# Stores of gathered x rows 4 dense slots apart from pair 22 on instead of 3.5 from pair 24 on, and the order check's sum two slots later

## The chip, the cores and the metric

The kernel runs on one core of a Trainium2 chip. Its time is the device time of one execution in microseconds. Three runs of the kernel before took 3002.48, 3004.16 and 3008.34 us; the median, 3004.16, is what the changed kernel is measured against.

## The reference

A graph of 50,000 nodes with 128 features each, and 12,500 edges, sorted by `dst` in the inputs. A Chebyshev network of five layers, a residual with a layer norm, a GIN network of three layers, and a residual with a layer norm again:

```python
def _cheb_layer(h, src, dst, dinv, W, b):
    hn = h * dinv[:, None]
    agg = jax.ops.segment_sum(hn[src], dst, num_segments=N_NODES)
    x1 = -(agg * dinv[:, None])
    return jnp.concatenate([h, x1], axis=-1) @ W + b
...
h = jnp.tanh(_cheb_layer(x, src, dst, dinv, W1, b1))
for _ in range(3):
    h = jnp.tanh(_cheb_layer(h, src, dst, dinv, W2, b2))
return _cheb_layer(h, src, dst, dinv, W3, b3)
...
for i in range(N_LAYERS):
    e = edge_attr @ Wl[i] + bl[i]
    msg = jax.nn.relu(h[src] + e)
    agg = jax.ops.segment_sum(msg, dst, num_segments=n)
    h = ((1.0 + 0.0) * h + agg) @ W[i] + b[i]
    h = jnp.where(h >= 0, h, NEG_SLOPE * h)
...
x = _layernorm(x + _L0_gnn_ref(x, src, dst, ...), axis=-1)
x = _layernorm(x + _L1_gnn_ref(x, edge_index, edge_attr_2, ...), axis=-1)
```

Only nodes that an edge points to get an aggregate; for all others both networks are a chain of dense layers.

## The kernel before

**Two kinds of work.** The dense work treats all nodes as if no edge pointed to them: 49 pairs of two halves (`q` 0 and 1) of 512 nodes each. For pair `k` the first network has five layers, and each layer and half is a dense slot: slot `at` of pair `k` is layer `at // 2`, half `at % 2`. I count slots through, so that slot 226 is pair 22, slot 6. A second network's pair (`gin`) runs beside the first one's later pairs, some 1.58 dense slots for each of its ten slots, and reads back what the first stored in `y_tab`. The sparse work redoes the nodes with edges in 25 blocks of 512 edges, from pair 34 on.

**Order.** `whole_plan` writes one list of pieces. Each engine runs through that list and takes the pieces it has a part in, in that order; the engines meet only in semaphores. Nothing is reordered later, so an instruction that waits holds up all that stands behind it on its engine.

**Preparation.** During the first 34 pairs the plan also holds the pieces `prep`, by pair and slot. `check` (pair 0) loads the edges' `dst` twice, the second one shifted by one. `flag` compares both on VectorE (`violations`, line 1556), sums them on TensorE (line 1039) and turns the sum into a flag on ScalarE (lines 1262 and 1265). At `sort` (pair 1, slot 6) VectorE, SyncE and GpSimd read that flag and sort the edges if it isn't zero; here they are sorted. `runs` then finds equal neighbours in 25 chunks, and `columns` (pair 6) has GpSimd issue 100 indirect stores and 200 indirect gathers on `node_tab`.

**Gathers of x.** Then GpSimd collects, for each of 25 blocks of edges, the x rows of source and destination: 8 gathers (line 927) into `new_rows[c % 2]`. SyncE stores each block to `src_dst_x` (line 772):

```python
if what == "gather_x":
    pool.wait_ge(keep_done, CHUNKS)
    wait(pool, src_dst_out[c % 2], 16 * (c // 2))
...
if what == "store_x":
    sp.wait_ge(src_dst_in[c % 2], 16 * 2 * ST * (c // 2 + 1))
    sp.dma_start(slot_rows(c, src_dst_x, 0), new_rows[c % 2][:, :, :]).then_inc(src_dst_out[c % 2], 16)
```

GpSimd has nothing but preparation in these pairs, so the slot of a `gather_x` says nothing to it; it waits for the store of two blocks earlier, since there are two buffers. SyncE also issues the loads of x (`x_t`, line 673), the stores of y (`y_tab`, line 783), the loads of `y_in` for the second network (line 794) and its output (`out_x`, line 800), in the plan's order. `gin_slot` puts `load_y` for the next pair at its slot 8, and TensorE's turn of that `y_in` (line 1051) is the next pair's slot 0.

Of the kernel before, what the change touches and what calls it, by code (L numbers as in the profile page):

```python
# [56 lines left out]

FIRST = 34
EARLY = 20
PREP_COLUMNS, PREP_X = 6, 23  # L60

COUPLED = PAIRS - 14

# [14 lines left out]
def dense_slot(k, l, q):  # L78

    at = 2 * l + q  # L80
    out = [("load_x", k + 1)] if at == 2 else []
    out.append(("dense", k, l, q))
    if k and at == 2:
        out.append(("norm1", k - 1))
    if at in (6, 7):
        out.append(("split_x", k + 1, at - 6))
    return out


def dense_turn(k, l, q):  # L90


    at = 2 * l + q
    if at in (0, 1) and 0 < k <= FIRST - 1:
        return [("turn_z", k - 1, at)]
    if at == 9 and k >= FIRST - 1:
        return [("turn_z", k, 0)]
    if at == 0 and k >= FIRST:
        return [("turn_z", k - 1, 1)]
    return []  # L100


def gin_slot(k, at):

    out = [("gin", k, at // 2, at % 2)]
    if at == 9 and k + 1 == EARLY:
        out.append(("norm2", k))
    if k not in (0, EARLY) and at == 0:
        out.append(("norm2", k - 1))
    if k < EARLY - 1 and at == 8:  # L110
        out.append(("load_y", k + 1))
    if EARLY <= k and at == 2:
        out.append(("load_y", k + 2))
    return out


def couple_slot(k, at):

    sub, at = divmod(at, 4)
    out = [("gin", k + at // 2, sub, at % 2)]  # L120
    if (sub, at) == (0, 0):
        out.append(("norm2", k - 1 if k == COUPLED else k - 2))
    if sub == 3 and at in (0, 2) and k + 2 < PAIRS:
        out.append(("load_y", k + 2 + at // 2))
    if (sub, at) == (4, 3) and k + 2 == PAIRS:
        out.append(("norm2", k))
    return out
# [24 lines left out]
def sparse_parts(phases):  # L152


    for ph in phases:
        for part in (gin_steps if ph in GIN else chebyshev_steps)(ph):
            inside = any(p[0] in ("in", "mm", "back") and p[2] in range(BLOCKS) for p in part)
            drain = any(p[0] == "back" and p[2] >= BLOCKS - DRAIN for p in part) or not any(
                p[0] in ("in", "mm", "back") and p[2] < BLOCKS - DRAIN for p in part)
            yield [p for p in part if 0 <= p[2] < BLOCKS], (GAP if not inside else DRAINED if drain else SLOTS)[ph]  # L160


def spread(parts, slots):

    parts = list(parts)
    share = len(slots) / sum(w for _, w in parts)
    plan, at, due = [], 0, 0.0
    for i, (slot, turn) in enumerate(slots):
        plan += slot + turn
        while at < len(parts) and (due <= i or i == len(slots) - 1):  # L170
            plan += parts[at][0]
            due += parts[at][1] * share
            at += 1
    return plan
# [8 lines left out]
def together(k):  # L183

    if k < COUPLED:
        return [k]
    k -= (k - COUPLED) % 2
    return [k, k + 1]
# [68 lines left out]

def whole_plan():

    prep = {(0, 1): ["check"], (1, 0): ["flag"], (1, 6): ["sort"]}  # L260
    for c in range(CHUNKS):
        prep.setdefault(divmod(20 + 3 * c // 2, 10), []).append(("runs", c))
    prep.setdefault((PREP_COLUMNS - 1, 9), []).append("rows")
    prep[PREP_COLUMNS, 1] = ["cast"]
    prep[PREP_COLUMNS, 4] = ["columns"]
    prep[PREP_COLUMNS + 1, 4], prep[PREP_COLUMNS + 2, 4], prep[PREP_COLUMNS + 3, 4] = ["attr"], ["split_attr"], ["store_attr"]
    for b in range(BLOCKS):
        prep.setdefault(divmod(10 * PREP_X + 7 * b // 2, 10), []).append(("gather_x", b))
        prep.setdefault(divmod(10 * PREP_X + 7 * b // 2 + 12, 10), []).append(("store_x", b))
    plan = [("split_x", 0, 0), ("split_x", 0, 1), ("prep", "weights")]  # L270
    done = 0
    for k in range(FIRST):
        for at in range(10):
            plan += dense_slot(k, at // 2, at % 2)
            for what in prep.pop((k, at), []):
                plan.append(("prep", *what) if isinstance(what, tuple) else ("prep", what))
            if (k, at) == (1, 9):
                plan.append(("load_y", 0))
            while done < 10 * EARLY and 10 * k + at >= 23 + done * (10 * FIRST - 24) / (10 * EARLY):
                plan += gin_slot(*divmod(done, 10))  # L280
                done += 1
            plan += dense_turn(k, at // 2, at % 2)
    plan.append(("prep", "coefficients"))
    assert not prep and done == 10 * EARLY
    slots = [(dense_slot(k, at // 2, at % 2), dense_turn(k, at // 2, at % 2))
             for k in range(FIRST, PAIRS) for at in range(10)]
    plan += spread(sparse_parts(HIDDEN), slots)
    last = PAIRS - 1
    plan += [("turn_z", last, 1), ("norm1", last), ("load_y", EARLY), ("load_y", EARLY + 1)]
    plan += spread(sparse_parts((L5, G1, G2)), [(gin_slot(k, at), []) for k in range(EARLY, COUPLED) for at in range(10)])  # L290
    slots = [(couple_slot(k, at), []) for k in range(COUPLED, PAIRS, 2) for at in range(20)]
    plan += spread(sparse_parts((G3,)), slots[:-TAIL_SLOTS])
    for slot, _ in slots[-TAIL_SLOTS:]:
        plan += slot
    plan = with_norms(plan) + [("out_done", k) for k in together(last)]

    return plan + [("scatter", b) for b in range(BLOCKS)]
# [16 lines left out]
def gnn_kernel(nc, x, x_turned, src, dst, attr_t, w1, b1, w2, b2, w3, b3, wl, bl, wg, bg, out):  # L314
# [5 lines left out]
    with ctx:  # L320
# [325 lines left out]
        def low_count(k, l, q):  # L646
            before = len(SPLIT_FIRST) * min(k, FIRST) + len(SPLIT_LATER) * max(k - FIRST, 0)
            return 2 * before + 2 * split_layers(k).index(l) + q + 1

        plan = whole_plan()  # L650

        def run(**steps):
# [379 lines left out]
        def _(pe):  # L1032
# [1 line left out]
            pe.wait_ge(weights_split, 1)  # L1034

            def prep(what, c=None):
                if what == "flag":
                    pe.wait_ge(violations_made, 1)
                    pe.matmul(pb[0:1, 0:SR], column_of_ones[:COLS, :], violations[:, :],
                              start=True, stop=True).then_inc(violations_summed, 1)  # L1040
                if what == "columns":
                    pe.wait_ge(rows_cast, 1)
                    pe.wait_ge(flag_made, 1)
                    for i in range(4):
                        last = pe.transpose(pb[:, i * COLS:(i + 1) * COLS], rows_f[:, i, :],
                                            ident[:COLS, :COLS])
                    last.then_inc(cols_t, 1)
# [168 lines left out]
            def come_in(ph, b):  # L1216
# [34 lines left out]
                turn(pb, scaled[q][:, :, D:2 * D], ST, SR).then_inc(turned, 1)  # L1251

            run(prep=prep, dense=dense, turn_z=turn_z, gin=gin, mm=mm_block, back=back, **{"in": come_in})

        @block.scalar
        def _(act):
            act.wait_ge(w1_in, 32)

            def prep(what, c=None):
                if what == "flag":  # L1260
                    act.wait_ge(violations_summed, 1)
                    act.activation(flag_row[:, :], pb[0:1, 0:SR], ACT.Copy,
                                   accum_out=flag_f[:, :]).then_inc(flag_summed, 1)
                    act.wait_ge(flag_summed, 1)
                    act.activation(flag_i[:, :], flag_f[:, :], ACT.Copy).then_inc(flag_made, 1)
                if what == "columns":
                    act.wait_ge(cols_t, 1)
                    act.activation(cols_f[:, :, :].rearrange("p a b -> p (a b)"), pb[:, 0:4 * COLS],
                                   ACT.Copy).then_inc(cols_done, 1)
# [169 lines left out]
            def scale_rows(ph, b):  # L1439
# [5 lines left out]
                last.then_inc(rows_scaled, 1)  # L1445

            run(prep=prep, turn_z=turn_z, dense=dense, gin=gin, scale=scale, state_split=state_split,
                agg_split=agg_split, new=new_block, rows=rows_block, scale_rows=scale_rows, attr=attr_round, scale_out=scale_out,
                **{"in": come_in})
# [394 lines left out]
```

## Time and profile before

| | |
|---|---|
| median of three runs | 3004.16 us |
| profiled execution | 3007.28 us |
| its span in the trace | 3005.2 us |
| TensorE busy | 2732.9 us (91%) |
| ScalarE busy | 2047.8 us (68%) |
| VectorE busy | 1980.1 us (66%) |
| GpSimd busy | 1394.7 us (46%) |
| mean granted TensorE clock | 0.962 |

The span is the part of the execution that the trace covers; 2.1 us lie around it. Busy shares are means over stages that are bound by different things, so the rows below are read by stretch: the order check lies in the first 45 us, the preparation ends near 1000 us. In the profile's names PE is TensorE, DVE VectorE, ACT ScalarE, POOL GpSimd and SP SyncE. Buffer numbers are left out of the names.

### The profile page before, as it was taken

Reading aid. Unit: us, or ns where it says so; the run is one execution under the profiler, and the core shown is the slowest. Engines: PE = TensorE matmul, PEld = TensorE weight load, DVE = VectorE, ACT = ScalarE, POOL = GpSimd, SP = SyncE. Lnnn points to the kernel's source line nnn. Section 1 sums busy time; section 2 is a strip of 40 time slices with the busy share of each in tenths; the row PEclk is TensorE's granted clock in tenths of the full one; section 3 lists DMA queues with packets and bytes.
Section 4 is the critical chain, followed back from the end, with each engine's and each line's share of the span. In section 5 each row is a group of like instructions: output and inputs, shape, how many; then the busy total and the mean of one; then the engine's idle time right before and its main releaser. Section 6 shows DMA issues by size and latency. Waiting matters only on the chain. (4 is left out here: it accounts for less than half of the span.)

```text
span 3005.2 us, 38382 instructions
## 1 busy us (share of the span) xinstructions
PE 2732.9 (91%) x11730; PEld 1888.9 (63%) x11730; DVE 1980.1 (66%) x5036; ACT 2047.8 (68%) x3525; POOL 1394.7 (46%) x1339
## 2 busy tenths in 40 slices
PE   7789999999998999999999999999888798998773
PEld 5557777777766665667777776777544465554431
DVE  4787787777766743356656665666588565667764
ACT  5457777767765677667767775677466787786765
POOL 0005777772777200044315342444353663757676
PEclk9899999999999999999999999999999899999886
DMA  2233222223454355456655665666676687896442
GB/s 67 78 84 73 61 62 70 54 61 101 141 157 146 108 182 203 169 169 226 221 173 188 214 217 161 195 211 203 204 243 207 187 262 217 262 288 189 144 140 96
DMA packets 462536, 483.55 MB, mean 161 GB/s; under 512 B 45564, under 2 KB 378641, under 8 KB 462330
## 3 DMA queue, kind: packets, MB, share of 16 engines
q1 hardware_dynamic: 414332, 388.95, 41.1%
q0 software_dynamic: 48000, 92.14, 11.0%
q8 instruction: 96, 1.57, 0.2%
q14 instruction: 108, 0.88, 0.1%
HBM read 251.34 MB, written 229.80 MB: 160 GB/s over the span
## 5 line engine op out<-in xcount | busy, mean ns | idle before, releaser
L927 POOL DMA_INDIRECT got<-h_tab,h_idx x400 | 412.2, 1031 | 885.9 <-DMA h_tab<-new_rows 427.0
L1290 ACT ACTIVATE h_t<-mm,b_s 128x512 f32<-128x512 f32 x784 | 494.3, 683 | 320.9 <-PE mm L1061 320.6
L1732 DVE TENSOR_TENSOR low<-h_t,high 128x1024 fp32r<-128x1024 f32 x264 | 321.9, 1220 | 297.0 <-ACT high L1294 296.6
L1061 PE MATMUL mm<-high,w_hi 128*128 128x512 f32 (+1 forms) x1056 | 452.5, 429 | 1.3 <-ACT high L1294 1.3
L1061 PE MATMUL mm<-high,w_lo 128*128 128x512 f32 (+1 forms) x1056 | 415.1, 393 | 0.0
L1061 PE MATMUL mm<-low,w_hi 128*128 128x512 f32 (+1 forms) x1056 | 287.1, 394 | 15.4 <-DVE low L1732 15.3
L1061 PE MATMUL mm<-h_t,w_s 128*128 128x512 f32 (+1 forms) x632 | 291.4, 596 | 0.0
L1294 ACT ACTIVATE high<-h_t 128x1024 fp32r<-128x1024 f32 x264 | 279.6, 1059 | 8.4
L927 POOL DMA_INDIRECT got<-g_tab,g_idx x200 | 216.3, 1081 | 143.8 <-DMA g_tab<-new_rows 69.6
L1761 DVE TENSOR_TENSOR_SCAN agg<-keep,agg,pa 128x512 f32<-128x512 bf16 x125 | 159.7, 1277 | 140.3 <-PE pb L1051 140.2
L1741 DVE SCALAR_TENSOR_TENSOR y_t<-y_t 128x512 f32<-128x512 f32 x252 | 172.9, 686 | 113.2 <-ACT y_t L1307 112.5
L1061 PEld LDWEIGHTS mm<-low,w_hi 128*128 128x128 f32 x1056 | 197.9, 189 | 62.8 <-DVE low L1732 20.9
L1061 PEld LDWEIGHTS mm<-high,w_hi 128*128 128x128 f32 x1056 | 200.7, 190 | 55.9 <-issue 16.7
L1061 PEld LDWEIGHTS mm<-high,w_lo 128*128 128x128 f32 x1056 | 200.8, 190 | 51.0 <-issue 15.1
L932 POOL DMA_INDIRECT node_tab<-scatter_val,scatter_idx x100 | 111.1, 1111 | 255.8 <-DVE src_idx L1590 225.6
L1341 ACT ACTIVATE scaled<-got,coef 128x256 f32<-128x256 f32 (+1 forms) x500 | 201.9, 484 | 21.6 <-DMA got<-h_tab,h_idx 21.6
L1363 ACT ACTIVATE agg_hi<-agg 128x1024 fp32r<-128x1024 f32 x75 | 79.4, 1059 | 167.9 <-DVE agg L1761 167.9
L1061 PEld LDWEIGHTS mm<-h_t,w_s 128*128 128x128 f32 x632 | 116.5, 193 | 113.8 <-issue 108.7
L1061 PE MATMUL mm<-y_t,wg_s 128*128 128x512 f32 x264 | 144.2, 645 | 26.7 <-DVE y_t L1741 19.5
L1773 DVE TENSOR_TENSOR state_lo<-state,state_hi 128x1024 fp32r<-128x1024 f32 x75 | 91.8, 1224 | 102.8 <-ACT state_hi L1355 102.8
L927 POOL DMA_INDIRECT got<-y_tab,y_idx x100 | 105.8, 1058 | 93.9 <-DMA y_tab<-new_rows 39.4
L1761 DVE TENSOR_TENSOR_SCAN agg<-keep,agg,scaled 128x512 f32<-128x512 bf16 x75 | 96.0, 1281 | 77.5 <-ACT scaled L1326 77.0
(239 smaller groups left out, 6473.5 us busy)
## 6 DMA issues: line engine op xcount, KB each, us to landing
state_x<-new SPq DMA_DIRECT2D x100, 512.0 KB, 5.0
h_tab<-new_rows SPq DMA_DIRECT2D x100, 512.0 KB, 5.9
state<-state_x SPq DMA_DIRECT2D x100, 512.0 KB
g_tab<-new_rows SPq DMA_DIRECT2D x100, 256.0 KB, 3.9
x_t<-in_x_turned SPq DMA_DIRECT2D x97, 256.0 KB, 4.2
y_in<-y_tab SPq DMA_DIRECT2D x69, 256.0 KB, 4.4
out_x<-y_in SPq DMA_DIRECT2D x69, 256.0 KB, 2.7
y_tab<-z_rows SPq DMA_DIRECT2D x65, 256.0 KB, 2.8
```

Of the source, the lines that this page charges most:

```text
L927: pool.indirect_dma_start(out=to, out_offset=None, in_=table, in_offset=bass.IndirectOffsetOnAxis(ap=index, axis=0)).then_inc(done, 16)
L932: pool.indirect_dma_start(out=table, in_=of, in_offset=None, out_offset=bass.IndirectOffsetOnAxis(ap=index, axis=0)).then_inc(done, 16)
L1061: last = pe.matmul(to[:, 0:cols], w, m, start=begin and i == 0, stop=end and i == len(weights) - 1)
L1290: last = act.activation(h_t[q][:, i, 0:c], mm[q][i][:, 0:c], ACT.Tanh, bias=bias[:, i:i + 1])
L1294: last = act.activation(high[q][:, :, 0:c], h_t[q][:, :, 0:c], ACT.Copy)
L1341: last = act.activation(scaled[q][:, j, 0:width], got[q][:, j, 0:width], ACT.Copy, scale=coef[:, t:t + 1])
L1363: act.activation(agg_hi[q][:, :, :], agg[q][:, :, :], ACT.Copy).then_inc(agg_high, 1)
L1732: dve.tensor_tensor(out=low[q][:, :, 0:c], in0=h_t[q][:, :, 0:c], in1=high[q][:, :, 0:c].bitcast(f32), op=ALU.subtract).then_inc(h_low, 1)
L1741: dve.scalar_tensor_tensor(out=tile, in0=tile, scalar=SLOPE, in1=tile, op0=ALU.mult, op1=ALU.max).then_inc(g_ready, 1)
L1761: last = dve.tensor_tensor_scan(agg[q][:, i, :], keep[:, SB * b:SB * (b + 1)], msg[q] if ph in GIN else bank[:, :], agg[1 - q][:, i, SB - ...
L1773: dve.tensor_tensor(out=state_lo[q][:, :, :], in0=state[q][:, :, :], in1=state_hi[q][:, :, :].bitcast(f32), op=ALU.subtract).then_inc(stat ...
```

## The change

The table of the preparation is changed in two ways. The pieces `gather_x` and `store_x` start at pair 21 instead of 23 and come every 4 slots instead of every 3.5, the store 12 slots after its gathers as before: gathers at slots 210 to 306, stores at 222 to 318 (before: 230 to 314 and 242 to 326). And the order check is split: VectorE compares at slot 0 of pair 1 as before (`flag`); the sum on TensorE and the flag on ScalarE have a piece of their own, `flag_sum`, two slots later.

```diff
@@ -57,7 +57,7 @@
 
 FIRST = 34
 EARLY = 20
-PREP_COLUMNS, PREP_X = 6, 23
+PREP_COLUMNS, PREP_X = 6, 21
 
 COUPLED = PAIRS - 14
 
@@ -257,7 +257,7 @@
 
 def whole_plan():
 
-    prep = {(0, 1): ["check"], (1, 0): ["flag"], (1, 6): ["sort"]}
+    prep = {(0, 1): ["check"], (1, 0): ["flag"], (1, 2): ["flag_sum"], (1, 6): ["sort"]}
     for c in range(CHUNKS):
         prep.setdefault(divmod(20 + 3 * c // 2, 10), []).append(("runs", c))
     prep.setdefault((PREP_COLUMNS - 1, 9), []).append("rows")
@@ -265,8 +265,8 @@
     prep[PREP_COLUMNS, 4] = ["columns"]
     prep[PREP_COLUMNS + 1, 4], prep[PREP_COLUMNS + 2, 4], prep[PREP_COLUMNS + 3, 4] = ["attr"], ["split_attr"], ["store_attr"]
     for b in range(BLOCKS):
-        prep.setdefault(divmod(10 * PREP_X + 7 * b // 2, 10), []).append(("gather_x", b))
-        prep.setdefault(divmod(10 * PREP_X + 7 * b // 2 + 12, 10), []).append(("store_x", b))
+        prep.setdefault(divmod(10 * PREP_X + 4 * b, 10), []).append(("gather_x", b))
+        prep.setdefault(divmod(10 * PREP_X + 4 * b + 12, 10), []).append(("store_x", b))
     plan = [("split_x", 0, 0), ("split_x", 0, 1), ("prep", "weights")]
     done = 0
     for k in range(FIRST):
@@ -1034,7 +1034,7 @@
             pe.wait_ge(weights_split, 1)
 
             def prep(what, c=None):
-                if what == "flag":
+                if what == "flag_sum":
                     pe.wait_ge(violations_made, 1)
                     pe.matmul(pb[0:1, 0:SR], column_of_ones[:COLS, :], violations[:, :],
                               start=True, stop=True).then_inc(violations_summed, 1)
@@ -1257,7 +1257,7 @@
             act.wait_ge(w1_in, 32)
 
             def prep(what, c=None):
-                if what == "flag":
+                if what == "flag_sum":
                     act.wait_ge(violations_summed, 1)
                     act.activation(flag_row[:, :], pb[0:1, 0:SR], ACT.Copy,
                                    accum_out=flag_f[:, :]).then_inc(flag_summed, 1)
```

On TensorE, in pair 1, the sum of the order check (line 1039) stands behind the x products of half 0 in the kernel before, ahead of the turn of pair 0's z:

```order
L1061 MATMUL mm<-x_hi,w_lo 128x512
L1061 MATMUL mm<-x_lo,w_hi 128x512
L1039 MATMUL pb<-violations,column_of_ones 1x128
L1056 MATMUL pa<-ident,z_t 128x128 x4
L1061 MATMUL mm<-x_hi,w_hi 128x512
L1061 MATMUL mm<-x_hi,w_lo 128x512
```

In the changed kernel that turn follows the products directly.

And this is where the sum stands now on TensorE, behind the `low` products of layer 1, half 0:

```order
L1061 MATMUL mm<-high,w_lo 128x512
L1061 MATMUL mm<-high,w_hi 128x512
L1061 MATMUL mm<-high,w_lo 128x512
L1061 MATMUL mm<-low,w_hi 128x512 x4
L1039 MATMUL pb<-violations,column_of_ones 1x128
```

It moved past two turns, six x products and the twelve products of layer 1, half 0. On ScalarE its two activations move past two emptyings of `pa`, two tanh steps and their `high`.

On SyncE, from pair 22 on, the kernel before has no store of x rows (`src_dst_x`) until the last of these rows:

```order
L783 DMA y_tab<-new 128x4x128 x2
L783 DMA y_tab<-z_rows 128x4x128 x2
L673 DMA x_t<-in_x_turned 128x512 x2
L800 DMA out_x<-y_in 128x4x128 x2
L794 DMA y_in<-y_tab 128x4x128 x2
L673 DMA x_t<-in_x_turned 128x512 x2
L783 DMA y_tab<-new 128x4x128 x2
L800 DMA out_x<-y_in 128x4x128 x2
L673 DMA x_t<-in_x_turned 128x512 x2
L783 DMA y_tab<-z_rows 128x4x128 x2
L772 DMA src_dst_x<-new_rows 128x4x256
```

The same stretch of SyncE in the changed kernel starts with the same x load:

```order
L783 DMA y_tab<-z_rows 128x4x128 x2
L673 DMA x_t<-in_x_turned 128x512 x2
L772 DMA src_dst_x<-new_rows 128x4x256
L800 DMA out_x<-y_in 128x4x128 x2
L772 DMA src_dst_x<-new_rows 128x4x256
L794 DMA y_in<-y_tab 128x4x128 x2
L772 DMA src_dst_x<-new_rows 128x4x256
L673 DMA x_t<-in_x_turned 128x512 x2
L783 DMA y_tab<-new 128x4x128 x2
```

Three stores of x rows now stand among the loads of pairs 22 and 23, one of them directly ahead of a `y_in` load.

Further on, in pairs 26 and 27, SyncE had a store of x rows directly ahead of the `y_in` load of slot 273:

```order
L783 DMA y_tab<-z_rows 128x4x128 x2
L772 DMA src_dst_x<-new_rows 128x4x256 x3
L800 DMA out_x<-y_in 128x4x128 x2
L673 DMA x_t<-in_x_turned 128x512 x2
L783 DMA y_tab<-new 128x4x128 x2
L772 DMA src_dst_x<-new_rows 128x4x256
L794 DMA y_in<-y_tab 128x4x128 x2
L772 DMA src_dst_x<-new_rows 128x4x256 x2
```

Now the stores ahead of that load stand before `out_x`, the x load and the y store:

```order
L783 DMA y_tab<-z_rows 128x4x128 x2
L772 DMA src_dst_x<-new_rows 128x4x256 x3
L800 DMA out_x<-y_in 128x4x128 x2
L673 DMA x_t<-in_x_turned 128x512 x2
L783 DMA y_tab<-new 128x4x128 x2
L794 DMA y_in<-y_tab 128x4x128 x2
L772 DMA src_dst_x<-new_rows 128x4x256 x2
```

The store that stood directly ahead of the `y_in` load comes after it. GpSimd's and VectorE's own rows are the same in both kernels.

## Rows read from the trace of the kernel before

**Rows 1.** TensorE's waits, 30 to 260 us: in total, times, longest

```profile
PE pb L1039 <- DVE violations L1556: 4.2, 1, 4.2
```

**Rows 2.** Timeline of TensorE: start us, us, engine, line, [idle before <- releaser]

```profile
36.35 0.40 PE L1061 MATMUL mm<-x_lo,w_hi 128*128 128x512 f32 x1
40.98 0.46 PE L1039 MATMUL pb<-violations,column_of_ones 100*1 100x128 f32 x2 [4.23 <-DVE violations L1556]
...
42.71 0.63 PE L1061 MATMUL mm<-x_hi,w_lo 128*128 128x512 f32 x1
...
45.07 0.48 PE L1061 MATMUL mm<-high,w_hi 128*128 128x512 f32 x1
```

**Rows 3.** Timeline of ScalarE at the same place

```profile
38.08 1.06 ACT L1294 ACTIVATE high<-h_t 128x1024 fp32r<-128x1024 f32 x1
...
42.52 0.60 ACT L1276 ACTIVATE z_rows<-pa 128x512 f32<-128x512 f32 x1 [0.45 <-PE pa L1056]
...
48.13 1.27 ACT L1290 ACTIVATE h_t<-mm,b_s 128x512 f32<-128x512 f32 x2 [0.36 <-PE mm L1061]
```

**Rows 4.** Timeline of VectorE at the same place

```profile
39.17 1.23 DVE L1732 TENSOR_TENSOR low<-h_t,high 128x1024 fp32r<-128x1024 f32 x1 [3.02 <-ACT high L1294]
```

**Rows 5.** TensorE's waits, 680 to 1010 us

```profile
PE pc L1051 <- DMA y_in<-y_tab: 15.5, 2, 8.5
```

**Rows 6.** Waits of SyncE's queue, 680 to 1010 us

```profile
SPq L772 <- DMA new_rows<-in_x,x_dst_idx: 180.3, 22, 14.3
```

**Rows 7.** Timeline of SyncE's queue, pairs 22 to 27

```profile
683.58 1.47 SPq L673 DMA_DIRECT2D x_t<-in_x_turned  x2
...
742.56 15.35 SPq L772 DMA_DIRECT2D src_dst_x<-new_rows  x2
...
837.08 0.36 SPq L772 DMA_DIRECT2D src_dst_x<-new_rows  x1
837.53 1.32 SPq L794 DMA_DIRECT2D y_in<-y_tab  x2
```

**Rows 8.** Timeline of TensorE at its two waits

```profile
841.24 1.11 PE L1051 MATMUL pc<-ident,y_in 128*128 128x128 f32 x4 [7.01 <-DMA y_in<-y_tab]
...
941.52 0.69 PE L1051 MATMUL pc<-ident,y_in 128*128 128x128 f32 x2 [8.47 <-DMA y_in<-y_tab]
```

**Rows 9.** Timeline of VectorE: z of pairs 23 and 26

```profile
727.61 0.74 DVE L1727 SCALAR_TENSOR_TENSOR z_t<-mm,b_s,x_t 128x512 f32<-128x512 f32 x1
...
811.75 0.74 DVE L1727 SCALAR_TENSOR_TENSOR z_t<-mm,b_s,x_t 128x512 f32<-128x512 f32 x1
```

**Rows 10.** Timeline of GpSimd, gathers of x rows

```profile
696.35 1.05 POOL L927 DMA_INDIRECT new_rows<-in_x,x_dst_idx  x1 [0.30 <-issue]
745.67 0.94 POOL L927 DMA_INDIRECT new_rows<-in_x,src_idx  x1 [48.27 <-DMA src_dst_x<-new_rows]
...
755.00 0.95 POOL L927 DMA_INDIRECT new_rows<-in_x,x_dst_idx  x1 [0.30 <-issue]
...
999.88 1.18 POOL L927 DMA_INDIRECT new_rows<-in_x,x_dst_idx  x1 [0.30 <-issue]
```

**Rows 11.** GpSimd alone by windows: length, busy us (instructions), clock, DMA share, GB/s

```profile
745.00:1001.00 256.00, 197.80 (x184) 0.96 0.51 148
```

**Rows 12.** TensorE alone by windows

```profile
728.00:812.00 84.00, 83.89 (x355) 1.00 0.49 144
812.00:879.00 67.00, 59.99 (x237) 0.92 0.51 149
...
905.00:974.00 69.00, 60.53 (x239) 0.93 0.50 148
```

**Rows 13.** Timeline of TensorE: the turns of `y_in` that need two loads

```profile
701.22 0.60 PE L1051 MATMUL pc<-ident,y_in 128*128 128x128 f32 x4
...
746.32 0.60 PE L1051 MATMUL pc<-ident,y_in 128*128 128x128 f32 x4
```

**Rows 14.** Timeline of TensorE after a short wait

```profile
97.53 1.20 PE L1061 MATMUL mm<-low,w_hi 128*128 128x512 f32 x4 [2.55 <-DVE low L1732]
```

## The prediction

> **What bounds the kernel now.** I read the page first (TensorE busy 91% of the span, so what counts is what TensorE waits for), then TensorE's own waits in the two stretches that the change touches, then the timelines of the engines it waited for.
>
> *Start.* In the first 260 us TensorE has one wait that belongs to the order check: 4.2 us for VectorE's comparison [rows 1]. The timeline shows it: the last of the six x products of pair 1, half 0 starts at 36.35, and nothing runs until the sum at 40.98 [rows 2]. ScalarE had finished tanh and `high` by 39.14 [rows 3]. VectorE needed that `high` for `low` (39.17 to 40.40) and only then compared [rows 4]. So an in-order engine stands before an instruction that isn't needed yet, while x products and turns of half 1, whose inputs are there, stand behind it.
>
> *Pairs 22 to 33.* TensorE waits only twice, 15.5 us in all, both times for a load of `y_in` [rows 5]. SyncE, which issues those loads, waits 22 times and 180.3 us for gathers of x rows before `store_x` [rows 6]. So the chain is GpSimd's gathers, then a store of x rows on SyncE, then the `y_in` load that stands behind it, then TensorE. In the timeline, the store of block 9 goes out at 837.08, the load at 837.53, TensorE's turn runs at 841.24 after 7.01 idle [rows 7, 8]; once more at 941.52 after 8.47 [rows 8].
>
> Why at these two places: the plan puts stores 3.5 dense slots apart from slot 242 (pair 24, slot 2) on, and `load_y` at slots 242, 257, 273, 289, 305, 321. A store stands in the same slot ahead of the load at 273 and 305 (and at 242, where the gathers had long been done); at 257, 289 and 321 the last store is 1 to 2 slots earlier. A dense slot lasts 2.80 us: z of pair 23 at 727.61, of pair 26 at 811.75, 84.1 us for 30 slots [rows 9]. So the plan asks for a block each 3.5 x 2.80 = 9.8 us. GpSimd makes one in 11.1 us: from 745.67 to 1001.1 it issued 184 gathers, 23 blocks of 8, practically without a wait for a store [rows 10, 11]. The stores fall behind by 1.3 us a block, until TensorE stands still.
>
> **What these stalls cost.** Their idle time is 15.5 us [rows 5]. The granted clock is 0.92 over 812 to 879 and 0.93 over 905 to 974, against 1.00 in the stretch before them [rows 12]. A mean of c between the full level (2.4 GHz) and half of it (1.2) means that 2(1-c) of the stretch ran at half speed, and half of that is lost: 0.08 x 67 + 0.07 x 69 = 10.2 us, if TensorE had worked all that time. It was idle for part of it, so I take half, 5.1. Sum 20.6 us. From above: 355 products in 84 us make 4.23 a us, so stretches of 67 and 69 us with 237 and 239 products lack 10.9 and 12.5 us [rows 12], 23.4 together. From below: the idle time alone, 15.5. I take 20.6, which lies between them and is built from the causes.
>
> **The change part by part.**
>
> *Sum two slots later.* The same instructions, moved on TensorE and ScalarE alone. TensorE: turn at 36.7, six x products of half 1 (about 0.24 us apart at full clock, 84 us over 355 [rows 12]), to about 38.7. Then it waits for ScalarE to empty `pa`, which follows `high`: 39.14 + 0.60 = 39.7 [rows 3], one microsecond of idle. The second turn brings it to about 40.05, and the first `high` product of layer 1 starts there instead of at 45.07 [rows 2]: 5.0 us. `high` (39.14) and `low` (40.40) are there in time [rows 3, 4]. Tanh of layer 1 then starts 5.0 us before 48.13, and ScalarE is free for it [rows 3]. What is late next: ScalarE carries the flag (from the sum's end at about 41.4 to 42.52 - 0.45 = 42.07, some 0.65 us) later, between activations that leave it 0.36 us idle [rows 3]; I charge 0.3. Gain 4.7. The clock drop after the wait (0.63 us products at 42.71 [rows 2]) lies inside the 5.0. Bounds: nothing, if the branch on the flag (slot 6 of pair 1, on VectorE, SyncE and GpSimd) or the chunk loads behind it absorbed it, since the flag now comes at about 46 instead of 42, and 5.0, if ScalarE hides the flag. The branch stands four slots behind the new place of the sum, so the flag should be there. All that follows is tied to this pipeline, so I let the 4.7 stand to the end.
>
> *Gathers and stores.* GpSimd's own order is the same: `gather_x` waits for no dense slot, only for the store two blocks back. So really the stores move: 222, 226, ..., 318 instead of 242, 245, 249, ..., 326. Blocks 0 and 1 were gathered by 697.4, and GpSimd then sat 48.27 us [rows 10]; now it goes on. Stores ask for a block each 4 x 2.80 = 11.2 us, GpSimd needs 11.1: the backlog no longer grows. It isn't zero: SyncE reaches store 0 at about 685.1, behind the x load of 683.58 [rows 7], while its gathers land at 688. What queues behind the waiting store on SyncE are `out_x`, `y_in`, x loads and y stores. Block by block:
> - Landing: the last gather of block 2 ends 755.00 + 0.95 = 755.95, and its store is issued at 742.56 + 15.35 - 0.36 = 757.55, 1.6 us later [rows 7, 10]. Block 1 ends at 697.40, so store 1 (slot 226) goes at 699.0, and the `y_in` load stands in that same slot. Store to turn took 841.24 - 837.08 = 4.2 us [rows 7, 8], so `y_in` is there at 703.2. TensorE wants it at 701.22 [rows 13]: a new stall of 1.9 us.
> - Block 5 (slot 242, again with a load): 697.4 + 4 x 11.1 + 1.6 + 4.2 = 747.6, wanted at 746.32 + 1.9 = 748.2 [rows 13]. With GpSimd 0.3 us a block slower it is 748.8. I take 2.2 us for both together.
> - The other loads, at 257, 273, 289, 305, 321, now have their last store 3 slots (8.4 us) ahead. Backlog is under 9 us and a load has some 5 us to spare (its slot is 3.2 slots, 8.8 us, ahead of its use, and 841.24 - 837.53 = 3.7 of them it needs), so nothing ends late there. x loads, used a whole pair later, neither.
> - Clock: a wait of 2.55 us at 97.53 left the next products at full speed [rows 14], so 2.2 us costs nothing more.
>
> The trace has a gather end at 755.95 and its store 1.6 us later [rows 7, 10]. The Trainium skill (DMA: Bandwidth & Descriptors, Anatomy of one DMA) gives such a transfer about 2.0 us fixed plus bytes over 436 GB/s, for 64 KB an estimate of 2.15 us; counted from the end of the gather's row the first new stall would be 2.4 instead of 1.9, and the sum 0.5 smaller.
>
> GpSimd's gathers average 1.39 us from start to start [rows 10, 11], though a quick one takes 0.95 + 0.30 [rows 10]. The Trainium skill (SBUF — State Buffer, Who interferes with whom) says that VectorE's casts and tensor_scalar in a two-port mode and GpSimd's work lock each other out of a shared port; VectorE's work per pair is unchanged, so by it the 11.1 holds in pairs 22 to 24 too. With no such lock a block would take 8 x 1.25 = 10.0 us there, block 5 would be early, and the 2.2 would be 1.9.
>
> **Sum.** -4.7 - 20.6 + 2.2 = -23.1. The profiled execution took 3007.3 (span 3005.2), 3.1 above the median of 3004.2; 2984.2 / 3007.3 = 0.9923, so 2981.
>
> **Rivals.**
> - *B, the early stores cost more.* If block 1 or 5 lands 2 us later, both loads at 226 and 242 stall 4 us or more, and the clock falls each time as after the 4.2 us wait [rows 2]: 2 x (4 + 2.5) = 13 instead of 2.2 (2.5 is half of the 5.1 above). 2992. For it: the margin at 242 is 0.6 us. Against: no traffic was added. 0.15.
> - *C, only the middle is gained.* The 4.7 us vanishes in the VectorE and chunk chain of pairs 2 to 6. 2986. 0.10.
> - *D, the stalls stay.* The gathers are not tied to slots, and y_in loads that were late for another reason (a y store, a VectorE step) stay late: only the start is gained, 2999.5. Against: store and load are 0.45 us apart [rows 7]. 0.09.
> - *E, slower: GpSimd's pace becomes TensorE's.* From pair 22 on there is no reserve of two finished blocks. If a block takes P us, TensorE loses 24 x (P - 11.2), less some 4 us of room (5 + 8.4 - 9), plus 2.2 and about 5 for the clock. That outweighs the 25.3 gained from P = 12.1 (1.52 us a gather) on. At 1.60 (P = 12.8) it is 24 x 1.6 - 4 + 7 = 41, so 3020. For it: 1.25 us gathers average 1.39, so some take far longer. Against: it is the mean of 184, and the last of them took 1.18 [rows 10]. 0.08.
>
> The likeliest, both gains, 0.58, with its own range of 2976 to 2987 (23.4 + 4.7 with no new stall is 28.1; 15.5 + 4.7 - 2.5 is 17.7). With B and C inside, the range is 2975 to 2994. Faster by over 0.2% (6 us, what a measurement of this kernel can tell): A, B, C, 0.83. Within: D, 0.09. Slower: E, 0.08.
>
> **What would show it.** TensorE's wait for `violations` gone, and `high` products of pair 1 at 40; the sum behind `low` of half 0. Gathers without the 48 us gap, ending near 950. SyncE's wait for gathers still large. TensorE's waits for `y_in` 1 to 3 us, near 697 and at most one more near 742. Clock 1.00 from pair 22 to 33. Wrong if `y_in` waits over 3 us remain, if a block takes over 12 us, or if the 4.7 is gone before 245.

## The result, and the profile after

The changed kernel takes 2981.03 us (median of 5 runs, 2977.31 to 2987.55), the kernel before 3003.09 on the same chip (5 runs, 3000.88 to 3008.34). The ratio is 0.9923, 95% interval 0.9912 to 0.9935, so it is faster by 0.65 to 0.88%. Predicted were 2981, 2975 to 2994. The profiled execution took 2977.3 us, 3.7 below that median, which the reader should keep in mind below.

The page's head of the changed kernel: span, busy times, and the clock by 40 slices.

```profile
span 2975.2 us, 38382 instructions
...
PE 2717.7 (91%) x11730; PEld 1880.6 (63%) x11730; DVE 1981.0 (67%) x5036; ACT 2048.8 (69%) x3525; POOL 1398.4 (47%) x1339
...
PEclk9899999999999999999999999999999999999887
```

The number of instructions is what it was. The wait for `violations` [rows 1] isn't in the list of TensorE's waits from 30 to 260 us any more. What is left are waits that the change didn't aim at. The two for `low` and for `y_in` (us in total, times, longest), first in the changed kernel:

```profile
PE mm L1061 <- DVE low L1732: 13.6, 8, 3.9
PE pc L1051 <- DMA y_in<-y_tab: 9.1, 2, 5.9
```

and in the kernel before, which had both of them too:

```profile
PE mm L1061 <- DVE low L1732: 14.9, 8, 3.9
PE pc L1051 <- DMA y_in<-y_tab: 6.9, 2, 4.0
```

The timeline of TensorE at the place of [rows 2]:

```profile
36.27 0.39 PE L1061 MATMUL mm<-x_lo,w_hi 128*128 128x512 f32 x1
...
39.69 0.63 PE L1056 MATMUL pa<-ident,z_t 128*128 128x128 f32 x4 [1.19 <-ACT z_rows L1276]
40.07 0.48 PE L1061 MATMUL mm<-high,w_hi 128*128 128x512 f32 x1
...
42.00 1.07 PE L1061 MATMUL mm<-low,w_hi 128*128 128x512 f32 x4
43.00 0.38 PE L1039 MATMUL pb<-violations,column_of_ones 100*1 100x128 f32 x2
```

The first `high` product starts at 40.07 instead of 45.07. The four `low` products take 1.07 us, full speed. The sum runs at 43.00 with nothing in brackets: VectorE's comparison had long been done. ScalarE carries the flag between activations of layer 1, as the answer to [rows 3]:

```profile
44.40 1.06 ACT L1294 ACTIVATE high<-h_t 128x1024 fp32r<-128x1024 f32 x1
45.37 0.25 ACT L1262 ACTIVATE flag_row<-pb 1x128 f32<-1x128 f32 x1
```

In pairs 22 to 33, TensorE's only wait for a load [rows 5], and the wait of SyncE's queue for gathers [rows 6], are now:

```profile
PE pc L1051 <- DMA y_in<-y_tab: 1.3, 1, 1.3
```

```profile
SPq L772 <- DMA new_rows<-in_x,x_dst_idx: 172.4, 25, 12.0
```

SyncE waits as long as before, and TensorE hardly at all. A long wait in a queue says only that the queue has little else to do; what matters is who needs what stands behind it. The timeline of SyncE's queue and of TensorE at the two places that the prediction named:

```profile
691.46 0.37 SPq L772 DMA_DIRECT2D src_dst_x<-new_rows  x1
691.92 1.34 SPq L794 DMA_DIRECT2D y_in<-y_tab  x2
...
739.42 0.36 SPq L772 DMA_DIRECT2D src_dst_x<-new_rows  x1
739.88 1.30 SPq L794 DMA_DIRECT2D y_in<-y_tab  x2
```

```profile
696.82 0.66 PE L1051 MATMUL pc<-ident,y_in 128*128 128x128 f32 x4
...
743.45 0.66 PE L1051 MATMUL pc<-ident,y_in 128*128 128x128 f32 x4 [1.32 <-DMA y_in<-y_tab]
```

The load at slot 226 is issued at 691.92 and its turn follows 4.9 us later; the one at slot 242 costs 1.3 us. Over the whole stretch the granted clock is 1.00; TensorE alone by windows (length, busy us and count, clock, DMA share, GB/s), first of the changed kernel, then of the one before:

```profile
660.00:1000.00 340.00, 338.41 (x1417) 1.00 0.46 138
```

```profile
660.00:1000.00 340.00, 324.41 (x1343) 0.97 0.45 132
```

**Where the time went, pair by pair.** VectorE's first `z_t` row of each pair is a clock for the dense work. This table gives, in us, how much later (+) or earlier (-) it starts than in the profile of the kernel before. I read it for every kernel that ran.

```
pair (before at)   0 (33.68)  1 (65.44)  5 (222.25)  21 (670.97)  26 (811.75)  31 (973.55)  38 (1336.38)  span
changed              -0.08      -4.60      -4.67       -4.71        -2.80        -23.28        -27.03    2975.2
changed, again       -0.08      -4.59      -2.87       -2.92        -1.45        -21.91        -25.46    2972.8
changed, third       -0.02      -4.52      -3.53       -3.60        -3.60        -24.08        -24.27    2981.5
e1 sum alone         +0.98      -3.57      -2.30       -2.31        -2.33         -2.52         -2.64    2999.1
e2 stores alone      +1.17      +1.03      +1.52       +1.46        +3.63        -16.86        -16.38    2985.6
e3 start 23, 4       +0.48      -3.78      -3.44       -3.49        -3.51        -23.99        -24.02    2981.2
e4 start 21, 3.5     +1.04      -3.46      -2.42       -2.40       +12.62         +5.81         +4.09    3006.8
e5 start 22, 4       +1.19      -3.31      -2.68       -2.70        -2.70        -23.18        -22.83    2978.9
e6 chunk 0 early     +0.14      -4.38      -8.61       -8.67        -8.65        -29.13        -28.14    2971.0
e6 again             +0.66      -3.85      -8.78       -8.87        -8.89        -29.35        -30.94    2974.5
e7 nine gathers      +0.06      -4.44      -3.69       -3.76        +6.37         -3.38         +3.32    3005.0
e8 load ahead        +0.01      +0.07      -0.09       -0.11        -0.11         -0.05         -0.04    3001.7
```

Executions start up to 1.2 us apart (column of pair 0), so I read differences along a row. The span of the kernel before is 3005.2.

### The profile page after: what moved, and what is told of

Same layout as the page of the kernel before. It is cut to its first block and busy times, and to the rows that moved or that the text cites. A ratio compares the mean times of both kernels' runs of the same rounds, so it can differ in the third digit from the quotient of the medians.

```text
span 2975.2 us, 38382 instructions
## 1 busy us (share of the span) xinstructions
PE 2717.7 (91%) x11730; PEld 1880.6 (63%) x11730; DVE 1981.0 (67%) x5036; ACT 2048.8 (69%) x3525; POOL 1398.4 (47%) x1339
```

## The experiments

Three theories stood after the result. **Spacing:** stores asked for every 11.2 us instead of 9.8 keep up with GpSimd's 11.1, and nothing else is needed. **Head start:** blocks finished two pairs earlier are what spares TensorE. **Shared slot:** a store that stands directly ahead of a `y_in` load is what delays the load, and a plan in which they don't meet would do.

### The two parts apart

e1 is the changed kernel with the old stores, e2 the kernel before with the new ones:

```diff
 e1, against the changed kernel
-PREP_COLUMNS, PREP_X = 6, 21
+PREP_COLUMNS, PREP_X = 6, 23
-        prep.setdefault(divmod(10 * PREP_X + 4 * b, 10), []).append(("gather_x", b))
-        prep.setdefault(divmod(10 * PREP_X + 4 * b + 12, 10), []).append(("store_x", b))
+        prep.setdefault(divmod(10 * PREP_X + 7 * b // 2, 10), []).append(("gather_x", b))
+        prep.setdefault(divmod(10 * PREP_X + 7 * b // 2 + 12, 10), []).append(("store_x", b))
 e2, against the changed kernel
-    prep = {(0, 1): ["check"], (1, 0): ["flag"], (1, 2): ["flag_sum"], (1, 6): ["sort"]}
+    prep = {(0, 1): ["check"], (1, 0): ["flag"], (1, 6): ["sort"]}
```

> The sum of the order check two slots later alone; gathers and stores of x rows as before (start at pair 23, every 3.5 slots). Theory (both parts gain, and they add): 3003.1 - 4.7 = 2998.4 us; in the trace z of every pair from 1 to 25 about 4.7 us earlier than in the kernel before, and TensorE's two waits for y_in in pairs 26 to 30 still there, some 15 us. Rival (the gain of the start is given back in the preparation of pairs 2 to 6): 3003 us, and z of pair 10 where it was before.

> Gathers and stores of x rows from pair 21 on every 4 slots alone; the sum of the order check as before. Theory: the start gains nothing, z of pair 22 where it was before; TensorE waits for y_in once or twice near 701 and 746 us, 2 us in all; z of pair 31 some 18 to 19 us earlier than before; time 3003.1 - 18.4 = 2985 us. Rival (the two parts need each other): above 2992 us.

Measured: e1 3002.42 us, ratio 0.9984 (0.9971 to 0.9996), before 3005.71. e2 2983.19 us, ratio 0.9915 (0.9896 to 0.9933). The table shows e1 at -4.55 from pair 0 to 1, and -3.28 from pair 0 to 5; nothing of it moves later. In e2, pairs 0 to 5 show no gain (+0.35) and pairs 21 to 31 give 18.3. Timed, e1 lies 3.3 us below the kernel before instead of the expected 4.7, which its interval doesn't exclude; e2 lies 22.5 below. In e1 TensorE still waits for the same two loads:

```profile
PE pc L1051 <- DMA y_in<-y_tab: 15.6, 2, 8.4
```

So the parts are separate, and nearly all of the gain is the stores': 0.85% of e2 alone against 0.16% of e1.

### Spacing or head start

e3 keeps the new spacing and takes the head start away, e4 keeps the head start and takes the spacing away, e5 starts one pair earlier than e3:

```diff
 e3, against the changed kernel
-PREP_COLUMNS, PREP_X = 6, 21
+PREP_COLUMNS, PREP_X = 6, 23
 e4, against the changed kernel
-10 * PREP_X + 4 * b
+10 * PREP_X + 7 * b // 2
 e5, against the changed kernel
-PREP_COLUMNS, PREP_X = 6, 21
+PREP_COLUMNS, PREP_X = 6, 22
```

> The changed kernel with the gathers from pair 23 on instead of 21, still every 4 slots (stores at slots 242 to 338). Theory (the distance of the stores decides, since 4 slots last as long as GpSimd needs for a block): no wait of TensorE for y_in over 1 us in pairs 22 to 33, no new stall at slots 226 and 242 either, so 1 to 2 us below the changed kernel: 2979 us, unless the last stores, at slot 338, delay the first sparse blocks. Rival (the head start of two pairs decides, which keeps GpSimd's 48 us busy): the two waits for y_in are back, about 2998 us.

> The changed kernel with the stores every 3.5 slots from slot 222 on (222 to 306). Theory (distance decides): the stores ask for a block each 9.8 us, GpSimd makes one in 11.1 to 11.3, and there is no reserve at the start, so the backlog begins at 8 us and grows by 1.4 us a block; TensorE stands still at the loads behind stores in slots 226, 257 and 305 or near them, 15 to 25 us in all: 2996 to 3003 us. Rival (head start decides): as the changed kernel, 2981 us.

> The changed kernel with the gathers from pair 22 on, every 4 slots (stores at 232 to 328). Theory: the two finished blocks are enough for the start, the distance of 4 slots for the rest, and every y_in load has its last store one slot ahead or more: no wait for y_in over 1 us from pair 22 to 33; z of pair 31 minus z of pair 21 as in the kernel with start 23 and distance 4, some 20.5 us less than in the kernel before; time 2981 us. Rival (one slot between store and load is too little): waits of 2 to 7 us at the loads in slots 242, 257, 273, 289, 305 and 321, above 2990 us.

Measured: e3 2980.93, ratio 0.9914 (0.9898 to 0.9931). e4 3007.78, ratio 1.0001 (0.9991 to 1.0010). e5 2976.63, ratio 0.9902 (0.9886 to 0.9919), before in its group 3005.84. e3 and e5 have no wait for `y_in` at all from 660 to 1010, and gain 20.5 from pair 21 to 31. e4 waits four times, 18.8 us, and takes longer than the 2996 to 3003 that were expected. TensorE's timeline in e4:

```profile
749.85 1.11 PE L1051 MATMUL pc<-ident,y_in 128*128 128x128 f32 x4 [5.77 <-DMA y_in<-y_tab]
...
797.31 1.11 PE L1051 MATMUL pc<-ident,y_in 128*128 128x128 f32 x4 [3.80 <-DMA y_in<-y_tab]
...
848.75 0.66 PE L1051 MATMUL pc<-ident,y_in 128*128 128x128 f32 x4 [1.90 <-DMA y_in<-y_tab]
...
901.38 1.11 PE L1051 MATMUL pc<-ident,y_in 128*128 128x128 f32 x4 [7.33 <-DMA y_in<-y_tab]
```

With 3.5 slots such stalls appear two pairs earlier and more often, since there is no reserve; with 4 slots they are gone at all three starts, but for a wait of 1.2 to 1.9 us in some profiles with the start at pair 21. It isn't the distance from the last store to the load either: from the load at slot 257 on it is three slots in the changed kernel and in e3, but only one in e5, which doesn't wait. The spacing decides. The head start of the change as made does harm if anything: it uses up the reserve and costs the wait at 743.45. How much later a start is best the timed runs don't tell: 2981, 2981 and 2977 for pair 21, 23 and 22 have intervals that overlap.

### Backlog or shared slot

e8 is the kernel before, with every store placed behind the `y_in` load of its own slot:

```diff
-            for what in prep.pop((k, at), []):
-                plan.append(("prep", *what) if isinstance(what, tuple) else ("prep", what))
+            due = prep.pop((k, at), [])
+            late = [what for what in due if what[0] == "store_x"]
+            for what in due:
+                if what not in late:
+                    plan.append(("prep", *what) if isinstance(what, tuple) else ("prep", what))
             ...
+            plan += [("prep", *what) for what in late]
```

> The kernel before, with only the order inside one slot changed: where a store of x rows and a y_in load share a slot (242, 273, 305), SyncE's load now stands ahead of the store. Theory A (the backlog of the stores is the cause, the shared slot only shows it): at 273 the wait of 7 us is gone, but GpSimd goes on at 11.1 us a block against 9.8, so the load at 289, one slot and a half behind its store, is late by some 8 us instead, and those at 305 and 321 by 2 to 4: 10 to 16 us of waits for y_in again, time 2998 to 3005 us. Theory B (a load directly behind a waiting store is the cause): both waits gone and nothing in their place, 2984 us.

Measured: 3003.93, before 3004.39, ratio 1.0002 (0.9991 to 1.0014). The stalls are 14.2 us instead of 15.5, in four pieces. In its timeline the load goes out 1.6 us ahead of the next store, and TensorE waits nevertheless. SyncE's queue, then TensorE:

```profile
929.80 0.36 SPq L776 DMA_DIRECT2D src_dst_x<-new_rows  x1
930.20 1.27 SPq L677 DMA_DIRECT2D x_t<-in_x_turned  x2
931.51 1.04 SPq L787 DMA_DIRECT2D y_tab<-z_rows  x2
932.69 2.13 SPq L804 DMA_DIRECT2D out_x<-y_in  x2
938.44 1.29 SPq L798 DMA_DIRECT2D y_in<-y_tab  x2
940.08 0.36 SPq L776 DMA_DIRECT2D src_dst_x<-new_rows  x1
```

```profile
941.47 1.11 PE L1055 MATMUL pc<-ident,y_in 128*128 128x128 f32 x4 [6.82 <-DMA y_in<-y_tab]
```

An earlier late store (929.80) has pushed back all that stands behind it: the x load, the y store and `out_x`. SyncE's last waits before this load, 930 to 940 us, show the link; the load stood 3.6 us for the landing of `out_x`, which reads the buffer of `y_in` that the load fills:

```profile
SPq L797 <- DMA out_x<-y_in: 4.1, 2, 3.6
```

The expectation had the wait at the load of slot 273 gone. It is 4.2 us (7.0 before) although that load stands ahead of its slot's store: the stores ahead of it were late already. The shared slot falls; the backlog holds.

### How much room GpSimd's pace leaves

The slower case of the prediction said: if a block takes over 12.1 us, the gain is gone. e7 tries the condition itself. It gathers a ninth time per block, 32 words a row into a spare tile that nobody reads, and SyncE waits for all nine:

```diff
+        spare = [sb(f"spare{q}", [P, 32]) for q in range(2)]
-                    sp.wait_ge(src_dst_in[c % 2], 16 * 2 * ST * (c // 2 + 1))
+                    sp.wait_ge(src_dst_in[c % 2], 16 * (2 * ST + 1) * (c // 2 + 1))
+                    gather(spare[c % 2][:, :], x, src_idx[:, ST * c:ST * c + 1], src_dst_in[c % 2])
```

> The changed kernel with a ninth gather for each block of x rows, of 32 words a row into a tile that nobody reads, so that GpSimd needs about 12.7 us for a block instead of 11.3, with all other engines' work unchanged. Theory (from pair 22 on GpSimd's pace becomes TensorE's once it is above the 11.2 us that 4 slots last; rival E of the prediction made real): TensorE's waits for y_in grow from 1.3 us to 20 or 30 us, z of pair 31 some 25 to 35 us later than in the changed kernel, time 3005 to 3020 us, no longer faster than the kernel before. Rival (GpSimd is off the path, two buffers and three slots absorb it): under 5 us more than the changed kernel, 2986 us.

Measured: 3007.83, before in its group 3005.84, ratio 1.0014 (1.0004 to 1.0024). GpSimd's first and last gather in e7:

```profile
668.70 0.94 POOL L928 DMA_INDIRECT new_rows<-in_x,src_idx  x1 [0.30 <-issue]
...
980.18 0.94 POOL L928 DMA_INDIRECT spare<-in_x,src_idx  x1 [0.30 <-issue]
```

That is 312.4 us for 25 blocks, 12.5 a block. In the changed kernel the first gathers of blocks 0 and 24 are these, 24 blocks apart, 11.3 a block:

```profile
667.76 0.94 POOL L927 DMA_INDIRECT new_rows<-in_x,src_idx  x1 [0.30 <-issue]
...
939.12 0.95 POOL L927 DMA_INDIRECT new_rows<-in_x,src_idx  x1 [0.30 <-issue]
```

TensorE waits in e7 six times, 20.5 us; the row below is the longest of them:

```profile
PE pc L1053 <- DMA y_in<-y_tab: 20.5, 6, 6.6
```

```profile
751.10 1.12 PE L1053 MATMUL pc<-ident,y_in 128*128 128x128 f32 x4 [6.59 <-DMA y_in<-y_tab]
```

Against the changed kernel, z of pair 31 comes 19.9 us later (25 to 35 were expected) and z of pair 33, behind the last of the six waits, 26.7. One more gather per block, of 1.2 us, turns 0.8% faster into no faster. The gain stands on a demand of 11.2 us that meets a supply of 11.3.

### The wait behind the early gain

Some of the 4.6 us at pair 1 is lost by pair 5 in most profiles. The timelines of VectorE and TensorE in the changed kernel show on what the next pairs wait:

```profile
72.32 0.69 DVE L1476 TENSOR_TENSOR keep<-new_rows 128x512 bf16<-128x512 int32 x1 [5.33 <-DMA new_rows<-dst_x]
```

```profile
75.43 2.07 PE L1061 MATMUL mm<-low,w_hi 128*128 128x512 f32 x4 [3.88 <-DVE low L1732]
...
92.28 2.08 PE L1061 MATMUL mm<-low,w_hi 128*128 128x512 f32 x4 [2.22 <-DVE low L1732]
```

VectorE stands 5.3 us before chunk 0 of the search for equal neighbours, whose load SyncE issues only in pair 2, and `low` waits behind it. The change didn't bring this wait: in the kernel before VectorE stands 5.4 us there and TensorE 3.9. It is what the gain leaves in place. e6 is e5 with that load right behind `sort` in pair 1:

```diff
                 if what == "sort":
                     with if_unsorted(sp):
                         sort()
+                    load_chunk(0)
                 if what == "runs":
-                    if c == 0:
-                        load_chunk(0)
```

> The kernel with start 22 and distance 4, and SyncE loads the first chunk of dst at the piece sort (pair 1, slot 6) instead of at the first piece of runs (pair 2, slot 0), where it stands behind a y store and a y_in load. Theory (the start of that chain is one more place where an in-order engine holds back what isn't bound to it): VectorE's wait of 5.3 us for the first chunk and TensorE's wait of 3.9 us behind it are gone, and the drop of the clock with it: z of pair 5 4 to 6 us earlier than in the kernel with start 22 alone, 2976 us. Rival (the chain of chunks, load, compare, scan, store, is what lasts, and the wait moves to the next chunk): 0 to 2 us, 2980 us.

Measured: 2972.82 (2971.15 to 2972.93), ratio 0.9889 (0.9872 to 0.9905); in the same group e5 2976.63 and the changed kernel again 2978.03. Its timeline of SyncE's queue, then VectorE, then TensorE:

```profile
47.22 0.34 SPq L718 DMA_DIRECT2D new_rows<-dst_x  x1
```

```profile
67.14 0.68 DVE L1475 TENSOR_TENSOR keep<-new_rows 128x512 bf16<-128x512 int32 x1
...
73.08 0.69 DVE L1475 TENSOR_TENSOR keep<-new_rows 128x512 bf16<-128x512 int32 x1 [2.89 <-DMA new_rows<-dst_x]
```

```profile
76.24 1.21 PE L1060 MATMUL mm<-low,w_hi 128*128 128x512 f32 x4 [1.25 <-DVE low L1731]
...
87.76 1.36 PE L1060 MATMUL mm<-low,w_hi 128*128 128x512 f32 x4 [2.22 <-DVE low L1731]
```

The first chunk is there, the second costs 2.89 on VectorE, and TensorE's wait of 3.88 and half speed is 1.25 at full speed. By pair 5, counted from pair 0, it is 4.9 ahead of e5 (8.75 against 3.87), more than that one wait saves. At the second wait shown, 2.22 us in both kernels, the products behind it take 2.08 us in the changed kernel and 1.36 here. How the rest divides wasn't tried, and e6 doesn't show either what takes the part of the early gain that is lost.

### The same kernels again

> The changed kernel once more, for a second profile. Its first profile was its fastest execution, 26 us faster than the median of before, and gained 4 us in pairs 34 to 38 and 3 us near the end, where nothing was changed. Theory (those 7 us are variation between executions of the sparse part, which waits on DMAs): a time near 2981 us, z of pair 31 again 18 to 19 us nearer to z of pair 21 than in the kernel before, and the offset of z from pair 33 to 48 constant or moving by a few us in either way. Rival (the earlier end of the gathers helps the first sparse blocks): again 3 to 4 us gained between pairs 33 and 38.

> Start 22, distance 4 and the early first chunk once more, to settle whether it beats the changed kernel: 2973 us, 5 us below it; z of pair 5 again 4 to 6 us earlier than with the chunk at pair 2. If the first result was an accident of the clock in pairs 2 to 6: 2977 us.

> The changed kernel a third time, beside it: 2979 us. Between pairs 33 and 38 its two profiles gained 3.6 us on the kernel before while the waits of TensorE there had the same length (2.1 to 2.2 us) and the matmuls behind them ran at full speed instead of half. If that is the phase of the clock, this profile may show either; if it belongs to the change, it shows the 3.6 us again.

Measured: changed again 2978.03, ratio 0.9911 (0.9895 to 0.9928); changed a third time 2979.87, ratio 0.9921 (0.9905 to 0.9936), before 3004.39; e6 again in the group of the latter 2975.43, ratio 0.9904 (0.9887 to 0.9921). The second profile of the changed kernel gains 3.6 us between pairs 33 and 38 like the first (3.8), as the rival in the first of these expectations said; the third gains 0.2, so this part doesn't belong to the change. e6 was 5.2 us faster than the changed kernel in one group and 4.4 in the other, on different chips. It is the fastest of all, and beats both kernels.

## Why the prediction held, and which of its steps did not

- **The sum, 5.0 at its place:** 5.0 in the timeline (45.07 to 40.07), with the second turn at 39.69 against 39.7 worked out and 1.19 us of idle against one. The flag on ScalarE was charged with 0.3; from pair 0 to 1 all ten profiles with the sum later show 4.26 to 4.55. So the term of 4.7 was 0.2 to 0.4 too large at its place.
- **"I let the 4.7 stand to the end" failed as a step.** What is left at pair 5, against pair 0, is 4.6 in the changed kernel's first profile, but 2.8 and 3.5 in the other two, and 3.3 with the sum alone. The sum of terms lacked one of up to 1.9. The loss falls in the pairs that the rival of an early gain lost in pairs 2 to 6 named, but its cause stays open. TensorE's waits for `low` don't grow: 14.9 us in the kernel before, 13.6, 14.9 and 14.1 in the three profiles. Those for `y_in` grow from 6.9 to 9.1, 9.1 and 9.4, but not with the sum alone (7.0), which loses 1.3 all the same. e6 shows how much the load of chunk 0 holds back these pairs: moved, it puts pair 5 at 8.7 and 9.4 ahead of pair 0, against 3.9 in e5. Timed, e1 gave 0.16% (0.04 to 0.29), where 4.7 is 0.156%, so the timed runs leave room for both sizes.
- **The middle stalls, 20.6:** e3 and e5, which remove them without a new stall, give 20.5 from pair 21 to 31. The clock's part, half of 10.2, was a choice and not worked out. The runs give 5.0 (20.5 less 15.5 of idle), so the factor was lucky.
- **The cause of the stalls,** demand of 9.8 us a block against supply of 11.1: held against the head start (e3, e4) and against the shared slot (e8). GpSimd's block took 11.3, not 11.1, in the changed kernel.
- **The new stall, 2.2:** 1.9 from pair 21 to 26 in the first profile (1.5 in the second, none in the third). Its place was wrong. I had given 1.9 to the load at slot 226 and 0.3 to that at 242; the trace shows about 0.2 and 1.3. Block 0 came in quickly (668 to 679), so block 1 was in time, and the pace of 11.3 then ate the 0.6 of room at slot 242. In e2 the stall lies where it was predicted, at slot 226, and with its size:

```profile
704.76 0.66 PE L1051 MATMUL pc<-ident,y_in 128*128 128x128 f32 x4 [1.91 <-DMA y_in<-y_tab]
```

  There GpSimd's first gather of x starts 4.0 us behind z of pair 21, as in the kernel before; in the changed kernel it starts 1.5 behind it, and 0.2 in the third profile, which has no stall. With these starts the prediction's own steps (two blocks, 1.6 and 4.2 us) give a late load in e2 and one just in time in the changed kernel. So the step that failed is the start of the gathers, which the prediction took from the kernel before. Why GpSimd gets there sooner stays open.
- **"2.2 us costs nothing more" in clock:** true in pairs 22 to 33 (granted clock 1.00), but the reason [rows 14] is no rule, as the last section shows.
- **The sum:** -23.1 against the profiled 3007.3 gives 2984.2. The first profile has -30.0, and the three timed medians of the changed kernel lie 22.1, 27.8 and 24.5 below those of the kernel before. Of the first profile's extra, 3.8 arises between pairs 31 and 38, where the change touches nothing; the third profile has 0.2 there. Two waits that leave a different clock (last section), behind z of pair 34 and z of pair 36, lie in that stretch, with 1.5 and 1.7 us behind them, and I put the difference down to them; that was read from the traces and not tried by an experiment. That the median met 2981 to a tenth is chance: the same kernel gave 2978 and 2980 in its other groups, and the terms of the early gain and of the new stall were both too large and partly cancel.
- **The rival of a slower kernel** had its mechanism right: at 12.5 us a block e7 isn't faster any more, against 12.1 as the point from which it decides. It came to 3008, while its formula, 24 x (12.5 - 11.2) - 4 + 7, gives 34 us, less 25.3, so 9 slower than before; measured were 2.0.

## What to carry to other kernels

Where a queue in order carries both a slow producer's stores and loads that the bounding engine needs, compare the demand per block with the producer's pace per block before anything else: here at 9.8 against 11.1 us it loses, at 11.2 it doesn't, but for some 2 us, and a head start only moves the place. A queue's own waits (180 us before, 172 after) don't tell whether anyone suffers; the bounding engine's waits do. After removing a wait look for the next one that the same engines meet, here the load of chunk 0, which was worth about as much as the sum (3.8 us from e5 to e6).

## What the runs showed of the hardware

Waits of the same length leave TensorE at full or half speed, depending on the execution. Some 12 us behind z of pair 34, TensorE waits 2.1 to 2.25 us for ScalarE in every kernel, with four turns behind it. The timeline of the kernel before, of the changed one, of the changed one again and a third time:

```profile
1075.38 1.09 PE L1056 MATMUL pa<-ident,new 128*128 128x128 f32 x4 [2.09 <-ACT res L1316]
```

```profile
1051.95 0.63 PE L1056 MATMUL pa<-ident,new 128*128 128x128 f32 x4 [2.23 <-ACT res L1316]
```

```profile
1053.34 0.63 PE L1056 MATMUL pa<-ident,new 128*128 128x128 f32 x4 [2.13 <-ACT res L1316]
```

```profile
1051.20 1.09 PE L1056 MATMUL pa<-ident,new 128*128 128x128 f32 x4 [2.08 <-ACT res L1316]
```

Four turns take 0.63 us at 2.4 GHz and 1.09 at 1.2 GHz (granted clock 1.00 behind the wait of the changed kernel, 0.50 in the one before). The 60 us from there have a granted clock of 1.00 (244 products) in the changed kernel, and 0.97 (239) in the one before; TensorE by windows, changed, then before:

```profile
1046.00:1106.00 60.00, 56.66 (x244) 1.00 0.59 204
```

```profile
1070.00:1130.00 60.00, 56.81 (x239) 0.97 0.56 194
```

The third profile of the same changed kernel has 0.97 and 240, so it isn't the kernel. From z of pair 34 to z of pair 36 it is 146.6 and 146.5 us in the first two profiles, 148.1 in the kernel before and 148.0 in the third profile. A wait of 2.18 us behind z of pair 36 does it again: 66.6 us from z of pair 36 to z of pair 37 in the first two, 68.3 in the other two. The longest wait isn't the slow one: 2.23 us left full speed, 2.08 didn't. It is the same for `low`: 2.55 us left 1.20 us for four products [rows 14], 2.22 us left 2.08 in the changed kernel, and 2.20 left 1.20 in its third profile. The drop can also come behind the first products, so that their length doesn't tell the price. In e6 the same four turns take 0.63 us, and the x products that follow run at half speed (0.63 us each, against 0.39 in the changed kernel):

```profile
1046.99 0.63 PE L1055 MATMUL pa<-ident,new 128*128 128x128 f32 x4 [2.17 <-ACT res L1315]
...
1048.42 0.63 PE L1060 MATMUL mm<-x_hi,w_lo 128*128 128x512 f32 x1
```

A wait of 4.02 us for `low` in pair 4 of e5 left 1.20 us for four products, and half speed for those behind them.

The Trainium skill (TensorE: Matmul & The Clock Gate, What's actually happening) says that the chip judges TensorE's activity over a window that runs free, so that one and the same kernel meets it in another phase each time. The three profiles of the changed kernel agree with it, though they don't show the window itself: 1.00, 1.00 and 0.97 behind one and the same wait.

So at some 2 to 2.5 us a wait's price in clock isn't told by its length here, and a single profile may differ from the next by about 1.5 us for each such wait, and by some 3.5 us in pairs 31 to 38, where there are two.
